# A quantised feed-forward rebuilt around 16-bit integers, with part of an attention's start moved into the stage ahead of it

**Profile.** One profiled execution on the slowest core, in us unless ns is written; L12 is line 12 of the kernel. 1 busy time (PEld: TensorE's weight loads), 2 busy tenths in 40 slices (PEclk: granted clock), 3 DMA queues, 4 the chain that ended last, 5 costly groups with the idle time before them and its releaser, 6 DMA issues. The chain is left out here.

```text
span 2732.6 us, 46143 instructions
## 1 busy us (share of the span) xinstructions
PE 2534.3 (93%) x16218; PEld 2365.5 (87%) x16218; DVE 1785.2 (65%) x2929; ACT 1353.7 (50%) x2357; POOL 430.8 (16%) x730
## 2 busy tenths in 40 slices
PE   5899999979999999999999999999999597999179
PEld 4688889979999999999999999999999475989167
DVE  9777875247667776676766776767667474258832
ACT  5421112335555555555655555655555345368732
POOL 3110100001111111111111111111111173011000
PEclk8899999989999999999999999999999798999689
DMA  6512233452222232222233222222221161012411
GB/s 196 184 65 93 76 99 115 132 155 73 80 75 73 82 110 75 75 74 81 84 95 85 75 74 75 81 82 78 74 75 52 46 184 50 27 67 86 169 39 54
DMA packets 177680, 243.57 MB, mean 89 GB/s; under 512 B 11659, under 2 KB 143755, under 8 KB 177540
## 3 DMA queue, kind: packets, MB, share of 16 engines
q1 hardware_dynamic: 176260, 234.41, 28.5%
q10 hardware_dynamic: 1280, 7.35, 0.7%
HBM read 195.57 MB, written 46.14 MB: 88 GB/s over the span
## 5 line engine op out<-in xcount | busy, mean ns | idle before, releaser
L134 PE MATMUL psum<-p_wh,p_ch 128*125 128x256 f32 x1536 | 442.0, 288 | 0.9 <-DVE p_kt L1286 0.9
L136 PE MATMUL psum<-p_wh,p_cl 128*125 128x256 f32 x1536 | 431.2, 281 | 0.0
L135 PE MATMUL psum<-p_wl,p_ch 128*125 128x256 f32 x1536 | 431.1, 281 | 0.0
L1234 ACT ACTIVATE p_p<-psum,p_negm 112x751 f32<-112x751 f32 x256 | 224.9, 884 | 313.8 <-DVE p_negm L1305 313.8
L134 PE MATMUL psum<-p_ch,p_wh 128*128 128x374 f32 (+1 forms) x1024 | 344.6, 337 | 16.0 <-DVE p_cl L1277 16.0
L136 PE MATMUL psum<-p_ch,p_wl 128*128 128x374 f32 (+1 forms) x1024 | 343.2, 335 | 0.0
L135 PE MATMUL psum<-p_cl,p_wh 128*128 128x374 f32 (+1 forms) x1024 | 343.0, 335 | 0.0
L134 PEld LDWEIGHTS psum<-p_wh,p_ch 128*125 128x125 f32 x1536 | 285.4, 186 | 1.1 <-DVE p_kt L1286 1.1
L135 PEld LDWEIGHTS psum<-p_wl,p_ch 128*125 128x125 f32 x1536 | 285.8, 186 | 0.0
L136 PEld LDWEIGHTS psum<-p_wh,p_cl 128*125 128x125 f32 x1536 | 285.2, 186 | 0.0
L1286 DVE TENSOR_TENSOR p_kt<-psum,p_kt 64x376 fp32r<-64x376 f32 (+1 forms) x256 | 140.2, 548 | 210.7 <-ACT p_kt L1217 208.9
(11 more groups left out here) (264 smaller groups left out, 5836.4 us busy)
## 6 DMA issues: line engine op xcount, KB each, us to landing
kv_land<-in_ctx_t SPq DMA_DIRECT2D x256, 376.0 KB, 3.3
p_q<-scratch_qT SPq DMA_DIRECT2D x64, 224.0 KB, 3.7
p_sq<-in_w_q SPq DMA_DIRECT2D x24, 384.0 KB, 3.6
scratch_wdq<-p_st SPq DMA_DIRECT2D x24, 384.0 KB, 2.6
kv_wland<-in_wkv SPq DMA_DIRECT2D x8, 1024.0 KB, 9.0
p_ctxn<-in_ctx SPq DMA_DIRECT2D x8, 896.0 KB, 9.2
kv_x<-scratch_x SPq DMA_DIRECT2D x14, 512.0 KB, 3.7
scratch_qT<-p_stage SPq DMA_DIRECT2D x56, 128.0 KB, 1.7
```

The source lines that it names most:

```text
L134: nc.tensor.matmul(out, a_hi, b_hi, start=first, stop=False)
L135: nc.tensor.matmul(out, a_hi, b_lo, start=False, stop=False)
L136: return nc.tensor.matmul(out, a_lo, b_hi, start=False, stop=last)
L1234: nc.scalar.activation(p[:, n % 4, 0:MK], psum[0:TT, 2 * i:2 * i + 2, :].rearrange("p a n -> p (a n)")[:, 0:MK], ACT.Exp, bias=negm[:, n % ...
```

**Starting point.**

- time before, median of 3 (lowest to highest): 2736.86 us (2734.95 to 2737.97)
- the profiled execution: its time, and its span: 2734.4 us, 2732.6 us
- mean granted TensorE clock: 0.965 of full speed
- busy share of the span: TensorE matmuls / VectorE / ScalarE / GpSimd: 93% / 65% / 50% / 16%
- attention starts on TensorE, last query matmul starts: 565.29 us, 549.01 us
- down product starts on TensorE, last up matmul starts: 2611.54 us, 2539.12 us

**Computes.**

```python
def _L1_xattn_ref(x, context, Wq, Wkv, null_kv, Wout, ln_scale, ln_bias):
    q = _split_heads(jnp.einsum('bnd,df->bnf', x, Wq))
    kv = jnp.einsum('bmc,cf->bmf', context, Wkv)          # 750 context rows of 1024 a sequence
    ...

def act_qdq(x):                                           # quantise by the maximum of the whole tensor
    qmax = 2.0 ** (ACT_BITS - 1) - 1.0                    # 32767
    scale = jnp.maximum(jnp.max(jnp.abs(x)) / qmax, 1e-12)
    return jnp.clip(jnp.round(x / scale), -qmax - 1.0, qmax) * scale

def _L1_ffn_ref(x, w_gate, w_up, w_down):                 # 512 -> 1536 -> 512
    x = act_qdq(x)
    up = act_qdq(x @ lpbq_dequant(w_up).T)
    gate = act_qdq(x @ lpbq_dequant(w_gate).T)
    sig = fixed_qdq_u16(jax.nn.sigmoid(gate))
    gate = act_qdq(gate * sig)
    o = act_qdq(gate * up)
    return o @ lpbq_dequant(w_down).T
...
x = x + jnp.tanh(g_xattn[1]) * _L1_xattn_ref(_layernorm(x, axis=-1), ctx_2048, ...)
x = x + jnp.tanh(g_ffn[1]) * _L1_ffn_ref(_layernorm(x, axis=-1), ...)
```

**Change tried.** Three things are done at once.

- At the end of the queries, ScalarE issues the stores of the queries (SyncE did), and the first group of key weights and the first half of the first context are split there, in tiles that outlive the phase; the attention no longer splits them itself.
- The two parts of the quantised feed-forward become one phase. The gates become 16-bit integers, their sigmoid product is made under the first seven up tiles, its scale under the eighth, its integers under the ninth to twelfth, and their absolute values under the last two. Up tiles are computed in the order 6 to 11, 0 to 5, and the last six stay on the chip. The largest product is found from absolute values in 16 bits by one fused product and maximum per tile, and the products are not kept.
- In the down product each token tile loads its up columns again, turns them to integers and multiplies them with the gates there.

The diff, cut to its core:

```diff
                         a(stage[:, e % RG, :], psum[:, BANKS[e % RG], 0:CW], ACT.Copy, scale=DH ** -0.5).then_inc(q_done, 1)
+                        act.wait_ge(q_done, e + 1)
+                        act.dma_start(d["qT"][P * g:P * (g + 1), CW * (k - CN):CW * (k - CN + 1)], stage[:, e % RG, :]
+                                      ).then_inc(q_kept[e % RG], 16)
                         if g in (4, 5) and k + 1 < 2 * CN:
                             hi(k + 1, g - 4)
+                        if g == 2 and k + 1 == 2 * CN:
+                            act.wait_ge(kv.w_in[0], 16)
+                            a(kv.wh[:, 0], kv.weights[:, 0], ACT.Copy).then_inc(kv.w_hi, 1)
+                        if 3 <= g <= 6 and k + 1 == 2 * CN:
+                            act.wait_ge(kv.c_in[g - 3], 16)
+                            a(kv.piece(kv.ch, g - 3), kv.context[:, g - 3], ACT.Copy).then_inc(kv.c_hi, 1)
...
+                dve.sem_inc(kv.c_lo, 4)
+                dve.wait_ge(kv.w_hi, 1)
+                v.tensor_tensor(kv.wl[:, 0], kv.weights[:, 0], f(kv.wh[:, 0]), ALU.subtract).then_inc(kv.w_lo, 1)
+                for j in range(4):
+                    dve.wait_ge(kv.c_hi, j + 1)
+                    v.tensor_tensor(kv.piece(kv.cl, j), kv.context[:, j], f(kv.piece(kv.ch, j)), ALU.subtract
+                                    ).then_inc(kv.c_lo, 1)
...
+    UNDER = 2 * KD * FF0
+    HOME = 4 * KC * GW + 2 * KC * HW
...
+        _, self.wh, self.wl, self.ch, self.cl = m.passing(
+            ("under", [P, self.UNDER], F32), ("wh", [P, 2, KC, self.GW], F32R), ("wl", [P, 2, KC, self.GW], F32R),
+            ("ch", [P, KC, self.HW], F32R), ("cl", [P, KC, self.HW], F32R))
+        self.w_hi, self.w_lo, self.c_hi, self.c_lo = m.sem("w_hi"), m.sem("w_lo"), m.sem("c_hi"), m.sem("c_lo")
...
-        wh, wl = m.sb("wh", [P, 2, KC, GW], F32R), m.sb("wl", [P, 2, KC, GW], F32R)
-        ch, cl = m.sb("ch", [P, 2, KC, HW], F32R), m.sb("cl", [P, 2, KC, HW], F32R)
         kt_ = m.sb("kt", [P, 2, HG, MP], F32R)
         v_ = m.sb("v", [P, 2, 6, HG, 2 * DH], F32R)
...
+        wh, wl = kv.wh, kv.wl
+        ch, cl = [kv.ch, m.sb("ch1", [P, KC, HW], F32R)], [kv.cl, m.sb("cl1", [P, KC, HW], F32R)]
...
+def phase_quantised_ffn(nc, psum, ident, tg, ymax, y_all, ohi, olo, d):
...
+    GATES = ((0,), (1, 2), (3, 4), (5, 6), (7, 8), (9, 10), (11,), (), (), (), (), ())
+    WHOLE = ((),) * 8 + ((0, 1, 2), (3, 4, 5), (6, 7, 8), (9, 10, 11))
+    SPREAD = (7, 3)
+    SIG = 1.5 * 2.0 ** 7
+    WS = NI1 // 3
+    KH = NI1 // 2
...
+        _, ut1, ut2, ow = m.passing(("fill", [P, 15 * T // 2], F32), ("ut1", [P, NI1, P], F32), ("ut2", [P, NI1, P], F32),
+                                    ("ow", [P, NI1, P], F32))
+        (_, g_), (whole_,) = m.shared([("under", [P, 3 * T // 2], F32), ("gate", [P, NI1, T], F32)],
+                                      [("whole", [P, 27, T], I16)])
+        yh, yl = m.passing(("yh", [P, KD, T], F32R), ("yl", [P, KD, T], F32R))
+        _, wdraw = m.passing(("wd_under", [P, NI1, D], F32), ("wd_raw", [P, NI1, D], F32))
+        wdh, wdl, ut0 = m.sb("wdh", [P, NI1, D], F32R), m.sb("wdl", [P, NI1, D], F32R), m.sb("ut0", [P, NI1, P])
+        m.sb("y_rest", [P, 2 * KD * T - 2 * NI1 * D - NI1 * P])
+        ut = [ut0, ut1, ut2]
+        (pr,), (sig,) = m.shared([("pr", [P, 2, NI1, P], F32)], [("sig", [P, 2, T], F32)])
+        (junk,), (xt,) = m.passing(("junk", [P, T], F32)), m.passing(("xt", [P, RX, D], F32))
...
+        g_tensor, g_vector, g_steps = spread_scale(nc, m, "g", ident, psum[:, 7, 0:P], gmax[:, 0:NI1], sg[:, :], ig[:, :])
...
+        def column(e):
+
+            return e if e < NI1 else (e - NI1 + NI1 // 2) % NI1
...
+        def up_slot(n):
+
+            return n % 4 if n < 10 else n - 6
+
+        def up_tile(n):
+
+            return sig[:, n - 10, :] if n >= 10 else y_all[:, up_slot(n), :]
...
+        def kept(j):
+
+            return up_tile(6 + j % NR)
...
+                sp.wait_ge(o_ready, NE * NC + RB)
+                for j in range(WS):
+                    sp.dma_start(part(wdraw, j), d["wdq"][2 * KD + j]).then_inc(wd_in[j], 16)
+                for j in range(NR, NI1):
+                    n = j - NR
+                    sp.wait_ge(u_abs, n + 1)
+                    sp.wait_ge(u_out[up_slot(NR + n)], up_stores(NR + n))
+                    sp.wait_ge(u_out[up_slot(n)], up_stores(n))
+                    sp.dma_start(kept(j), d["upT"][P * j:P * (j + 1), :]).then_inc(u_in[n], 16)
...
+                def load_up(e):
+                    sp.dma_start(ut[e % 3][:, :, :], d["upT"][:, P * e:P * (e + 1)].rearrange("(k p) t -> p k t", p=P)
+                                 ).then_inc(ut_in[e % 3], 16)
+
+                load_up(0)
+                sp.wait_ge(o_max, 4)
+                load_up(1)
+                load_up(2)
+                sp.wait_ge(o_max, NI1)
...
+                for j in range(NI1):
+                    pool.wait_ge(sig_ready, j + 1)
+                    nc.gpsimd.tensor_scalar(sig[:, j % 2, :], sig[:, j % 2, :], 1.0 - 2.0 ** -16, SIG, ALU.min, ALU.add
+                                            ).then_inc(sig_rounded, 1)
...
+                def integers(j):
+
+                    if j >= 3:
+                        act.wait_ge(silu_done, j - 2)
+                    a(gate_integer(j), g_[:, j, :], ACT.Copy, scale=ig[:, :]).then_inc(q_ready, 1)
+
+                def sigmoid(j):
+                    act.wait_ge(q_ready, j + 1)
+                    if j >= 2:
+                        act.wait_ge(silu_done, j - 1)
+                    a(sig[:, j % 2, :], gate_integer(j), ACT.Sigmoid, scale=sg[:, :]).then_inc(sig_ready, 1)
...
+                    if n == 10:
+                        act.wait_ge(silu_done, NI1)
+                    read(NI1 + n, n % 2, lambda c: up_tile(n)[:, CH * c:CH * (c + 1)])
+                    act.wait_ge(o_read, (NI1 + n) * NC + (NC + RB))
+                    t = column(NI1 + n)
+                    act.dma_start(d["upT"][P * t:P * (t + 1), :], up_tile(n)).then_inc(u_out[up_slot(n)], 16)
...
+                for n in range(NI1):
+                    e = NI1 + n
+                    if n + 1 < NI1:
+                        hi(e + 1, (e + 1) % 2, (e + 1) // 2)
+                    for j in GATES[n]:
+                        integers(j)
+                        sigmoid(j)
+                    for j in WHOLE[n]:
+                        if j == 0:
+                            act.wait_ge(t_steps, 6)
+                        a(gate_whole_tile(j), g_[:, j, :], ACT.Copy, scale=i2[:, :]).then_inc(gate_whole, 1)
+                    up_read(n)
...
+                def up_integers(e):
+
+                    act.wait_ge(ut_in[e % 3], 16 * (e // 3 + 1))
+                    a(whole(ut[e % 3][:, :, :]), ut[e % 3][:, :, :], ACT.Copy, scale=iu[:, :]).then_inc(ut_whole, 1)
...
+                for j in range(NI1):
+                    if j == 0:
+                        act.wait_ge(su_ready, 1)
+                        act.wait_ge(gate_abs, NI1)
+                    if j >= 3:
+                        act.wait_ge(o_max, j - 2)
+                    if j >= NR:
+                        act.wait_ge(u_in[j - NR], 16)
+                    a(up_abs_tile(j), kept(j), ACT.Abs, scale=iu[:, :]).then_inc(u_abs, 1)
+                wd_high(0)
+                up_integers(0)
+                wd_high(1)
+                wd_high(2)
+                for e in range(NP):
+                    for k0, k1 in halves(e):
+                        n = pieces(e) + (1 if k0 else 0)
+                        if n == 1:
+                            act.wait_ge(so_ready, 1)
+                        act.wait_ge(mixed, n)
+                        if e:
+                            act.wait_ge(o_lo, n - 1)
+                        a(ow[:, k0:k1, :], pr[:, e % 2, k0:k1, :], ACT.Copy, bias=MAGIC, scale=io[:, :]).then_inc(o_scaled, 1)
+                        act.wait_ge(o_scaled, n)
+                        if e >= 2:
+                            act.wait_ge(out_ready, e - 1)
+                        a(ohi[:, e % 2, k0:k1, :], ow[:, k0:k1, :], ACT.Copy, bias=-MAGIC).then_inc(o_hi, 1)
...
+                def silu(j):
+
+                    dve.wait_ge(sig_rounded, j + 1)
+                    v.scalar_tensor_tensor(out=g_[:, j, :], in0=sig[:, j % 2, :], scalar=-SIG, in1=gate_integer(j),
+                                           op0=ALU.add, op1=ALU.mult).then_inc(silu_done, 1)
+                    dve.wait_ge(silu_done, j + 1)
+                    v.tensor_reduce(g2max[:, j:j + 1], g_[:, j, :], AX.X, ALU.max, apply_absolute_value=True
                                     ).then_inc(g2_max, 1)
...
+                def gate_negative(j):
+
+                    dve.wait_ge(gate_whole, NI1 // 2 + 1 + j // 2)
+                    if j >= 3:
+                        dve.wait_ge(gate_abs, j - 2)
+                    v.tensor_scalar(up_abs_tile(j), gate_whole_tile(j), -1.0, None, ALU.mult).then_inc(gate_neg, 1)
+
```

(190 more changed lines are left out.)

274 lines of the change are left out of this document (54 added, 220 removed).

**Effect.** The edit hardly moved the run time (+0.15%).

The changed kernel takes 2743.44 us (median of 13 runs, 2738.15 to 2747.16), the kernel before 2737.65 us (13 runs, 2734.95 to 2740.97). The ratio estimated from all these runs is 1.0015, with a 95% interval of 1.0008 to 1.0022: 2 to 6 us slower (the medians differ by 5.8), where 35 us faster were forecast. In the profiled executions the spans are 2736.0 and 2732.6 us; that of the changed kernel is the fastest of its runs.

A forecast was written before the change was run, and what follows sets the result against it. TensorE, busy 93% of the span, was taken to stand still for VectorE where the change acts. Attention's start, up-to-down gap and stalls summed as 2737 - 10 - 29 + 1 = 2699; forecast 2702 us, range 2690 to 2720.

The forecast's parts named there:

- the attention's start: Between last query matmul and attention's first: TensorE can start soon after the barrier, at about 555, removing about 10 us.
- the gap between up and down: Between last up matmul and first down matmul: about 43 us instead of 72, 29 us less, through one fused VectorE pass.
- the 3 us put aside for small waits: Whole kernel: the sum gave 2699 us, the forecast said 2702, for small waits that could not be seen.
- 5 us of new stalls: Five up tiles with two sigmoid products each: 5 us of stalls added, less the 4 us stall there already.
- Last absolute values, last maximum and scale: Between up and down, before the fused passes: 9 us for the gates' absolute values ending, last maximum and its scale.
- First absolute tile: Between up and down, before the fused passes: 2 us for the first absolute tile.
- The fused passes: Between up and down: one VectorE pass of about 2.0 us for each of 12 tiles, 24 us instead of 48.
- Product scale and first half tile: Between up and down, behind the fused passes: 8 us for product scale and the first half tile's rounding and splitting.
- The prediction's slower case: Fused pass 4 us a tile, 16-bit negation and maximum 1.16 and 2.02 us, repeated up loads late: about 2745 us; slower 0.03.
- The down product: Last stretch, after the first down matmul: it stays bound by TensorE; no change in time was entered in the sum.

**Why the prediction was wrong.**

**The main cause of the result.** GpSimd's pass over the sigmoid went from 1.76 to 7.88 us a tile, since an addition and a multiplication became a minimum and an addition. There are twelve such passes; the last eleven follow each other under the up product without a pause, about 8.1 us from start to start, and hold back VectorE's sigmoid product and, behind it in VectorE's order, the low halves of the up weights that TensorE waits for. With the minimum left out of the changed kernel, and nothing else altered, it took 2704.5 us instead of 2743.44. That is 0.9877 of the kernel before: the forecast of 2702 us was near for a kernel without that minimum, and wrong for this one. In part the nearness is luck: the attention's start gave about 6 us where 10 were forecast and the gap between up and down 27 where 29 were, and the 3 us put aside for small waits made up for some of that.

**The step that failed.** Five of the twelve up tiles carry two sigmoid products each. The prediction counted 10.8 us of VectorE work for such a tile beside 9.7 us of matmuls, and put 5 us of new stalls against 4 us of old ones: +1 us. It counted VectorE and never priced GpSimd, whose instruction kept its name, its shape and its place. The two operations changed, and that was visible in the diff. Measured, the stretch from the first gate matmul to the last up matmul grew from 242.4 to 278.4 us. TensorE's wait for those low halves went from 4.2 to 25.6 us, which is 21 us of the 36. The other 15 are the same matmuls, busy 252.1 us instead of 237.3: between 2425 and 2520 us, with a stop of about 4 us in every tile with two sigmoid products, TensorE's granted clock averaged 0.82 of full speed, a mixture of its levels of 1.2 and 2.4 GHz. With the minimum left out the clock was 1.00 under those tiles, the matmuls were busy 237.7 us, and the stretch took 242.8 us, +0.4 where +1 was forecast.

**It is the operation, not its surroundings.** The same two operations in the other order took 6.54 us a pass and 2744.85 us in all. A minimum put into the kernel before, in place of its multiplication by 1.0, took its pass from 1.76 to 6.24 us and that kernel from 2737.07 to 2761.27 us. Why GpSimd's minimum is slow no run shows. The Trainium skill, in "GPSIMD Engine Reference" (section 4.1, Engine selection), calls elementwise passes with one input roughly line-rate on GpSimd, where it compares that engine with VectorE. The 1.76 us for 1792 elements a partition, beside 2.02 us for VectorE's sigmoid product of the same width, agree with that, and the 6.24 us do not.

**Why 8 us and not 6.** In the kernel before a pass with a minimum took 6.24 us, and the first pass of the changed kernel, with VectorE idle, 6.25; the second took 7.68 and the later ones 8.07. VectorE begins its sigmoid product, with two inputs in SBUF, within 0.1 us of such a pass; for the one that starts at 2442.86 us VectorE's timeline in the changed kernel shows:

```profile
2442.81 2.02 DVE L1987 SCALAR_TENSOR_TENSOR p_gate<-p_sig,p_whole 128x1792 f32<-128x1792 f32 x1 [2.14 <-POOL p_sig L1859]
...
2446.81 2.71 DVE L1979 TENSOR_TENSOR p_wl<-p_land,p_wh 128x512 fp32r<-128x512 f32 x1
```

The product's 2.02 us and an undisturbed pass of 6.25 make 8.27, near the 8.07 measured. In the run with the two operations in the other order it was VectorE's product that grew, to 6.10 and 4.24 us, and it ended when GpSimd's pass did. The two hold each other up: in both runs whichever began first kept its own time or nearly so (the product 2.02 us, the pass 6.23 or 6.78), and the other grew. The Trainium skill says so in "SBUF — State Buffer" (section "SBUF: two separate sides"): GpSimd and VectorE share a port pair as an exclusive lock, also against a VectorE instruction with two SBUF inputs, and whoever starts first keeps it for the whole instruction. Both traces agree for this product. They do not agree for every two-input pass: the low weights took 2.71 instead of 0.69 us in the middle of the pass and ended 1.4 us before it, by the recorded spans.

**The gap between up and down.** From the last up matmul to the first down matmul: forecast 43 us instead of 72, measured 45.4. Last absolute values, last maximum and scale: 10.4 us against 9 forecast. First absolute tile: 1.9 against 2. The fused passes: 26.3 against 24, since each also reads out an accumulator (0.08 us) and waits 0.17 us for the one before. Product scale and first half tile: 6.5 against 8. Negation and maximum of the gates' integers in 16 bits took 0.62 and 1.09 us, and the fused pass 2.03. The prediction's slower case, about 2745 us, priced them at 1.16, 2.02 and 4 us, so it was not met: the time came out near its 2745 us by a different road.

**The attention's start.** Forecast 10 us less. TensorE's idle time there fell from 16.0 to 5.5 us, and with this part of the change alone the kernel took 2730.89 us beside 2737.07, a ratio of 0.9979 (0.9968 to 0.9989): 6 us at the end, not 10. Two to four of the missing microseconds go by before the first softmax pass (40.4 to 42.9 us after the first matmul, 38.7 before): there TensorE waits 1.7 to 3.6 us instead of 0.9 for VectorE's low halves of the keys, and the same 253 matmuls are busy about 1 to 1.6 us longer, at a granted clock of 0.92 or 0.93 instead of 0.95. What makes the keys late no run isolates.

**The down product.** Forecast unchanged, measured 123.0 against 121.1 us. In the changed kernel without the minimum it took 122.9 us; there the second token tile waited 1.79 us for VectorE's low half of the products.

**What to carry to other kernels.**

Price every engine whose instruction changes, also the one with most idle time: look at the operations in it, not only at its name and shape. Here an engine busy for 16% of the span became the pace of a stretch that had been reckoned for VectorE and TensorE alone. When a chain of waits names an engine at equal steps, look first at the mean duration of that one group before and after; it pointed to the cause here, and leaving out the one operation showed it. The kernel before had the limit in VectorE's sigmoid product, which took 2.02 us with it, as the new product does without it: there the minimum was free.

**What the runs showed of the hardware that was not expected.**

- On GpSimd, for 128 x 1792 float32 values in SBUF, an addition and a multiplication take 1.69 us undisturbed; with a minimum as either of the two operations 6.23 to 6.28 us, 3.7 times as long.
- Which engine pays when GpSimd and VectorE meet depends on who comes first: GpSimd's pass went from 6.25 to 8.07 us, or VectorE's product with two SBUF inputs from 2.02 to 6.10 us. GpSimd's quick pass, in the changed kernel without the minimum, varied from 1.69 to 3.11 us beside the same VectorE work; the six that took over 2 us all ended 1.56 or 1.57 us after a VectorE product that had begun before them.
- A tensor pass of VectorE wholly in 16-bit integers took 1.09 us with two inputs and 0.62 us with one, for 1792 elements; the fused product and maximum, with 16-bit inputs and a float32 output, 2.03 us.
